# Moving the sums of the feed-forward weights from the attention stage to the projection stage, with their buffers in the space of the keys

## The diff under test

The 36 steps of `raw_load` and `make_sums` leave the loop over the attention's groups and go into GpSimd's loop over the projection blocks, six of them behind the `rstd` of each of the first six blocks. The buffers move to offsets 120 and 124 KB, where the keys (`k_hi`) lie during the attention and a folded weight's second half before the projections; so the first load waits for the folds, and the first load of the keys waits for all 36 stores.

```diff
-        raw, sums = at("raw", 2048, F16, 176), at("sums", 2048, F16, 180)
+        raw, sums = at("raw", 2048, F16, 120), at("sums", 2048, F16, 124)
...
             e.wait_ge(k_out, 32 * SPS)
             e.wait_ge(q_out, 32 * SPS)
             e.wait_ge(foldl_ok, 2 * DC)
+            e.wait_ge(ops_out, 16 * 2 * 36)
             load_k(0, 0)
...
             e.wait_ge(mhalf_ok, 1)
-            for st in range(NST):
-                e.wait_ge(mv_ok, NSUB * (st + 1))
-                if st > 0:
-                    e.wait_ge(xn_ok, NSUB * st)
-                e.tensor_scalar(vareps[:, :], mv_c[:, :, 1], eps, None, OP.add
-                                ).then_inc(rstd_ok, 1)
-                e.wait_ge(rstd_ok, 2 * st + 1)
-                e.tensor_tensor(rstd[:, :], vareps[:, :], mhalf[:, 0:NSUB], OP.pow
-                                ).then_inc(rstd_ok, 1)
...
+            for st in range(NST):
+                e.wait_ge(mv_ok, NSUB * (st + 1))
+                if st > 0:
+                    e.wait_ge(xn_ok, NSUB * st)
+                e.tensor_scalar(vareps[:, :], mv_c[:, :, 1], eps, None, OP.add
+                                ).then_inc(rstd_ok, 1)
+                e.wait_ge(rstd_ok, 2 * st + 1)
+                e.tensor_tensor(rstd[:, :], vareps[:, :], mhalf[:, 0:NSUB], OP.pow
+                                ).then_inc(rstd_ok, 1)
+                if st == 0:
+                    e.wait_ge(fold_mm, 2 * DC)
+                    raw_load(0)
+                for n in range(st * 6, min(st * 6 + 6, 36)):
+                    make_sums(n)
+                    if n + 1 < 36:
+                        raw_load(n + 1)
+
             for g in range(NG):
...
-                if g == 0:
-                    e.wait_ge(cq_ok, NG + 1)
-                    raw_load(0)
-                else:
+                if g > 0:
                     norm2_scale(g - 1)
-                for n in range((g - 1) * 6 // 5, g * 6 // 5):
-                    if 0 <= n < 36:
-                        make_sums(n)
-                        if n + 1 < 36:
-                            raw_load(n + 1)
                 if g > 0 and (g - 1) % 8 >= 4:
                     x2_sums(g - 1)
```

## The program it belongs to

```python
def _L0_attn_ref(x, Wqkv, bqkv, Wproj, bproj, gamma):
    qkv = x @ Wqkv + bqkv
    q, k, v = jnp.split(qkv, 3, axis=-1)
    attn = jnp.einsum('bqd,bkd->bqk', q, k) / math.sqrt(d)
    attn = attn * mask[None, :, :]      # gamma**(i-j) inside blocks of 128, 0 above, 1 elsewhere
    attn = jax.nn.softmax(attn, axis=-1)
    return jnp.einsum('bqk,bkd->bqd', attn, v) @ Wproj + bproj

def _L0_ffn_ref(x, w_gate, w_up, w_down):   # int32 weights, scaled by 1/127
    h = _silu(x @ wg.T) * (x @ wu.T)        # hidden 3072
    return h @ wd.T

x = L0_attn_x                               # (16, 2048, 1024) float32
x = x + _L0_attn_ref(_layernorm(x), ...)
x = x + _L0_ffn_ref(_layernorm(x), ...)
```

## Baseline

| what | value |
|---|---|
| three timed runs | 4166.01, 4591.92, 4900.82 us (median 4591.92) |
| profiled execution, its own time | 4164.65 us |
| span of the profiled execution, slowest core | 4163.1 us |
| spans of all cores | 4144.7 to 4163.1 us |
| TensorE busy | 3954.9 us (95%) |
| GpSimd busy | 1296.0 us (31%) |
| DMA share, granted clock, 212 to 875 us (projections) | 0.47, 1.00 |
| DMA share, granted clock, 875 to 1440 us (attention) | 0.67, 0.99 |
| DMA share, granted clock, 1440 to 1700 us (attention) | 0.77, 0.86 |
| TensorE's wait for the transposed probabilities (`at_lo<-p_lo`), all of it in the attention | 99.5 us in 7 waits, longest 44.0 us |

### Profiler output for the unedited kernel

The page is one execution under the profiler, slowest core; times in us unless marked ns, Lnnn a source line. Parts: engine busy times, 40 slices in busy tenths (PEclk is TensorE's granted clock), DMA queues, the critical chain, the costliest instruction groups (busy, mean ns, idle before and its releaser), DMA issues.

```text
span 4163.1 us, 51745 instructions; the slowest of 8 cores (4144.7 to 4163.1 us)
## 1 busy us (share of the span) xinstructions
PE 3954.9 (95%) x18252; PEld 1780.8 (43%) x18252; DVE 1653.9 (40%) x2317; ACT 756.5 (18%) x1140; POOL 1296.0 (31%) x1160
## 2 busy tenths in 40 slices
PE   8999999999999975999999598999999999999997
PEld 3444444444444432444444243444444444444443
DVE  4333333211243121213312344555555555555555
ACT  3111111110111010101101121222222222222221
POOL 0000000002343332233433243444445444444435
PEclk9999999999999988999999799999999999999998
DMA  5244444564567978687687574235222622253221
GB/s 159 64 121 112 137 126 133 137 182 97 111 155 164 191 181 230 151 182 182 163 190 185 192 205 125 66 121 191 81 77 64 241 64 91 70 190 122 73 80 69
DMA packets 654354, 569.67 MB, mean 137 GB/s; under 512 B 454419, under 2 KB 515859, under 8 KB 654100
## 3 DMA queue, kind: packets, MB, share of 16 engines
q1 hardware_dynamic: 508180, 396.45, 35.6%
q0 software_dynamic: 72960, 90.19, 9.1%
q10 hardware_dynamic: 72960, 79.71, 5.7%
HBM read 325.07 MB, written 180.36 MB: 121 GB/s over the span
## 4 chain that ended last, share of the span: by engine, by line
PE 86%; DMA 8%; SPq 2%; DVE 1%; issue 1%; ACT 1%; POOL 0%; DVEq 0%; ACTq 0%; POOLq 0%
PE ps L1354 26%; PE ps L1385 13%; PE ps L1319 13%; PE ps L1299 13%; PE ps L1280 8%; PE ps L1267 8%; DMA xb<-x_scr 4%; PE ps L1195 3%; SPq L308 2%; DMA x2t_scr<-xb 2%; DMA k_lo<-k_scr 1%; PE ps L1209 1%; DMA x_scr<-xst 1%; DMA r<-x_scr 1%; DVE xst L1049 0%
## 5 line engine op out<-in xcount | busy, mean ns | idle before, releaser
L1354 PE MATMUL ps<-x_hi,wgu 128*128 128x512 f16 x2688 | 696.0, 382 | 53.8 <-DMA wgu<-wgu_scr 43.7
L1354 PE MATMUL ps<-x_lo,wgu 128*128 128x512 f16 x2688 | 694.8, 381 | 0.0
L1385 PE MATMUL ps<-wd_op,h_hi 128*128 128x512 f16 x1344 | 511.1, 380 | 9.3 <-DVE h_lo L1057 9.3
L1385 PE MATMUL ps<-wd_op,h_lo 128*128 128x512 f16 x1344 | 511.0, 380 | 0.0
L1299 PE MATMUL ps<-k_hi,qt 128*128 128x512 f16 x2048 | 452.3, 382 | 14.1 <-ACT a L739 12.1
L1354 PEld LDWEIGHTS ps<-x_hi,wgu 128*128 128x128 f16 x2688 | 263.4, 98 | 377.6 <-issue 66.2
L615 POOL TENSOR_TENSOR acc<-acc,dt 128x512 f32<-128x512 f32 x288 | 354.9, 1268 | 192.7 <-DVE dt L1126 192.7
L1354 PEld LDWEIGHTS ps<-x_lo,wgu 128*128 128x128 f16 x2688 | 264.3, 98 | 321.3 <-issue 7.2
L1319 PE MATMUL ps<-v_hi,at_hi 128*128 128x512 bf16 x1024 | 234.9, 389 | 99.5 <-DMA at_lo<-p_lo 99.5
L1064 DVE TENSOR_TENSOR sg<-ps,sg 128x512 f32<-128x512 f32 x240 | 165.5, 689 | 402.0 <-PE ps L1354 310.8
L1299 PEld LDWEIGHTS ps<-k_hi,qt 128*128 128x128 bf16 x2048 | 201.3, 98 | 260.5 <-issue 22.7
(11 more groups left out here) (181 smaller groups left out, 4660.4 us busy)
## 6 DMA issues: line engine op xcount, KB each, us to landing
wgu<-wgu_scr SPq DMA_DIRECT2D x336, 256.0 KB, 2.7
wd_op<-wd_scr SPq DMA_DIRECT2D x168, 256.0 KB, 4.6
x_scr<-xst ACTq DMA_DIRECT2D x112, 256.0 KB, 2.6
x2t_scr<-xb SPq DMA_DIRECT2D x56, 512.0 KB, 3.2
xsA<-x SPq DMA_DIRECT2D x32, 512.0 KB, 4.5
qt<-q_scr SPq DMA_DIRECT2D x32, 512.0 KB, 7.0
xres<-x SPq DMA_DIRECT2D x32, 512.0 KB, 4.6
x_scr<-x1t POOLq DMA_DIRECT2D x32, 512.0 KB, 6.0
```

The lines of the kernel that those rows point to most:

```text
L1354: ins = e.matmul(BANK[g][CHAIN[k]], wgu[:, w0:w0 + 128], x[:, x0:x0 + 512], start=(FRESH[k] and p == 0 and dc == 0), stop=(p == 1 and dc = ...
L1385: ins = e.matmul(BANK[b][CHAIN[k]], h_at(2 * n + c, k, l)[:, j * 128:(j + 1) * 128], wd_op[:, k * 1024 + c * 512:k * 1024 + (c + 1) * 512] ...
```

## Expected

TensorE bounds the projections before the change; after it GpSimd paces the first six blocks. Projections 205 us later, less 30 us returned in the attention, net 175 us: 4340 us, 8 times in 10 between 4270 and 4400 us.

## Timing with the edit

The kernel now needs 5.7% more time.

The changed kernel takes 4403.16 and 4405.31 us where the kernel before takes 4166.01 and 4169.92 us: ratio 1.0567, 95% interval 1.0521 to 1.0612, some 236 us slower. The forecast was 4340 us, 4270 to 4400 us.

What follows compares the result with a forecast made beforehand.

Steps and rivals of the forecast that it cites:

- the shape of the loss: Projections: GpSimd paces the first six blocks, VectorE stops evicting, TensorE runs out of banks some 20 us later; 205 us lost.
- the length of a step: Projections: one sums step on GpSimd takes 17.8 us, DMA waits included; six need 107 us against a block's 82.9 us.
- the attention's gain: Attention: it loses the sums' traffic, so 30 us of TensorE's 99.5 us wait for transposes comes back.
- The keys' new wait lies inside this: Keys' first load: its wait for the sums' stores lies inside the 205 us by which the projections end later.
- the rival: Projections: both DMA waits shrink to about 3.5 us, a step takes 15 us; 4225 us, within 2%; chance 0.09.

## Review

### Why the prediction was right in its mechanism and short in its size

**The main cause.** The changed kernel is slower because GpSimd makes the reciprocal deviations, with which VectorE normalises the next block's rows, only after six sums steps (load weights, make their sums, store both), in order, and six steps take longer (108 to 127 us on core 5) than the 82.9 us of a block's matmuls. VectorE, which takes its work in order too, waited 321.9 us for the deviations and evicted nothing meanwhile; TensorE waited 225.2 us for its evictions. With only the deviations moved off GpSimd, and every sum left where the change put it, the blocks were back at 85 us on average and the kernel went from 4403 to 4237 us. That is shown, not argued.

**Right: the shape of the loss.** The forecast said that GpSimd would pace the first six blocks, that TensorE would run out of banks some 20 us after VectorE stops, and that 220 us would remain once the last deviations had come. VectorE stopped at 228 us and TensorE at 247 us; from the last step's end at 909.2 us to the end of the projections at 1129.3 us it was 220 us.

**Wrong: the length of a step.** The forecast failed at one term of its sum, the wait for the load of a step. It took 17.8 us for a step "with the lighter DMA traffic of the projections": 8.0 us of work, 5.5 us for the stores, and for the load 4.3 us, close to the lower of the two waits that the kernel before showed (4.2 and 10.2 us). Measured, a step took 19.4 us on core 5: the wait for the load was 6.1 us (221.1 us in 36), the wait for stores 4.9 us (170.5 us in 35, two of them counted to "issue"), the rest 8.4 us. The 36 steps with their first load came to 698 us where the forecast had 648 us: the sums ended at 909 us, not at 860 us, and the projections came out 254 us late, not 205 us.

The trace of the kernel before had a nearer price. GpSimd waited eight times for a load there, 55.3 us in all or 6.9 us each, and the loads took 5.4 to 6.8 us from issue to landing at the median (out<-in, queue, count, size, us to landing):

```profile
raw<-wuT POOLq DMA_DIRECT2D x24, 256.0 KB, 6.8
raw<-wdT POOLq DMA_DIRECT2D x24, 256.0 KB, 5.4
```

And 4.3 us left no room: even in a step of the changed kernel beside which no other queue of the core moved anything, the load's wait was 4.6 us, and the step took 16.7 us. The traffic was not light once the sums were in it. The share of the DMA engines rose from 0.47 to between 0.68 and 0.78 in five of the six blocks, as high as in the attention from which the step had been priced (0.67 and 0.77). That this traffic made the difference between 16.7 and 19.4 us is read from these figures; no run changed the traffic alone.

```profile
212.00:329.00 117.00, 38.59 (x172) 16.89 (x170) 15.36 (x24) 5.55 (x8) 53.18 (x55) 0.67 0.54 104
329.00:448.00 119.00, 86.92 (x386) 38.40 (x385) 30.88 (x46) 13.95 (x21) 51.54 (x51) 0.86 0.78 168
...
806.00:914.00 108.00, 85.41 (x385) 38.04 (x384) 30.82 (x45) 13.76 (x21) 46.27 (x48) 0.90 0.68 180
```

These are stretches of core 5 of the changed kernel, about a block each: stretch, its length, busy us of TensorE, its weight loads, VectorE, ScalarE and GpSimd, granted clock, DMA share, GB/s.

**Right: the attention's gain.** The forecast gave back 30 us, since the sums' traffic leaves the attention. From the first scores to the end of the kernel the four cores of core 5's die took 26 to 41 us less than before. Core 5 took 41 us less, of which 31 us is TensorE's shorter wait for the transposed probabilities (99.5 to 68.9 us).

So 175 us were forecast and 236 us measured. Core 5 lost 213 us: against the forecast its projections ended 49 us later, from the steps, and the attention gave back 11 us more. Its neighbours lost 218 to 242 us: on core 6, whose steps took 19.7 us, the first scores came 268 us late and 26 us came back. The kernel's time counts the slowest core.

**"The keys' new wait lies inside this": right, but a second cost stood behind it.** In the changed kernel the keys waited for nothing, since GpSimd had held the projections back until the sums were done. As soon as the deviations were moved off GpSimd, the 36 steps took longer (732 us) than the eight blocks (681 us), and the first scores waited 73.9 us for keys and queries queued behind the last store. With two buffers besides, the sums ended inside the projections, and the kernel took 4148 to 4156 us, 0.9977 (0.9962 to 0.9991) of the time before. With both waits gone the new place thus comes out a quarter of a per cent ahead: core 5 gained 40 us from the first scores on and lost 14 us before them. How much of that the place alone is worth is not shown, since the kernel before was not run with two buffers.

**Not the rival.** The forecast's way to "no change", steps of 15 us, would have needed both DMA waits to shrink to some 3.5 us. Where no other queue of the core moved anything they were still 4.1 and 4.6 us, and six such steps of 16.7 us make 100 us, more than a block. Even with the wait for loads hidden by a second buffer a step took 15.2 us, and the kernel was 1.8% slower than before (0.9% to 2.8%). That the traffic itself slows the projections is refuted as the main cause: with the deviations off GpSimd and two buffers the DMA share was 0.95 over the projections (up to 1.06 in a block), and TensorE waited 9.4 us for transposes there; with two buffers alone it waited 24.0 us for them.

### What to carry to other kernels

An engine with much idle time is not free for any work: ask what short operation stands behind the new work in its queue, and compare the whole stretch of new work between two of these operations, its DMA waits included, with the time between two needs for them. Price moved DMA waits by the traffic that will be there after the move, the moved bytes among it, and take for a range of waits more than its lower end. And when the first wait is taken away, look for the next one that it hid: here a buffer's reuse that held the keys back.

### What the runs showed of the hardware

GpSimd and VectorE slowed each other where their work met. From 205 to 915 us of the changed kernel, while the sums were made, VectorE's multiply of `xnA` by `wc_b` took 1477 ns on average, 1225 ns before, and its normalisation of `xnA` 956 ns, 803 ns before. GpSimd's sums took 1.14 to 1.15 us each while VectorE stood still; the four made as it started again, from 325 us on, took 1.15, 2.13, 1.60 and 1.95 us. The groups of VectorE (line, engine, operation, names, shapes, count, busy us, mean ns, idle before), before and after:

```profile
L905 DVE SCALAR_TENSOR_TENSOR xsA<-xnA,wc_b 128x1024 f32<-128x1024 f32 x28 | 34.3, 1225 | 3.1
...
L900 DVE TENSOR_SCALAR xnA<-xsA,mv,rstd 128x1024 f32<-128x1024 f32 x28 | 22.5, 803 | 0.0
```

```profile
L906 DVE SCALAR_TENSOR_TENSOR xsA<-xnA,wc_b 128x1024 f32<-128x1024 f32 x21 | 31.0, 1477 | 2.3
...
L901 DVE TENSOR_SCALAR xnA<-xsA,mv,rstd 128x1024 f32<-128x1024 f32 x21 | 20.1, 956 | 321.9 <-POOL rstd L553 321.9
```

The Trainium skill, page "SBUF — State Buffer", section "SBUF: two separate sides", says that the two engines share a pair of ports that one of them holds for a whole instruction, when VectorE's operation has two SBUF inputs or runs in a mode that uses both ports. The trace agrees in kind: VectorE's two operations grew by at most 0.8 us and GpSimd's sums by at most 1.0 us, no more than about one operation of the other engine, and the medians, 1226, 812 and 1142 to 1151 ns, stayed where they were. It was a small cost here: the mean of the gate and up sums rose from 1168 ns, over their four lines, to 1251 ns, 0.3 us for each step.

After its wait of 78.4 us TensorE's first eight matmuls took 3.57 us, and eight at full clock take 1.89 us: it came back near its lower level of 1.2 GHz, and the granted clock of the wait itself, 247 to 320 us, was 0.53. The granted clock of the first six blocks was 0.67 to 0.90. That cost next to nothing here, since GpSimd set the pace: only after the last wait did it stand in the way, where 24 matmuls took 8.2 us in place of 5.2 us.
